# Routed rows and sums of a mixture-of-experts kernel loaded in seven portions to fixed places

**Trace summary.** One profiled execution on the slowest core, in us unless ns is written; L12 is line 12 of the kernel. 1 busy time (PEld: TensorE's weight loads), 2 busy tenths in 40 slices (PEclk: granted clock), 3 DMA queues, 4 the chain that ended last, 5 costly groups with the idle time before them and its releaser, 6 DMA issues. The chain is left out here.

```text
span 340.9 us, 6882 instructions
## 1 busy us (share of the span) xinstructions
PE 293.8 (86%) x2184; PEld 159.6 (47%) x2185; DVE 129.0 (38%) x383; ACT 221.1 (65%) x336; POOL 158.8 (47%) x271
## 2 busy tenths in 40 slices
PE   4998769998999898989899789999997487899970
PEld 2354312222222222223134366765597487899960
DVE  0699300202020110202024564475344233678881
ACT  2254369999999999999998575522544234466620
POOL 5698213434242434347522200277787003567773
PEclk9999569999999999999999989999999877999996
DMA  5489968453939798404000000011533301233200
GB/s 153 163 278 292 330 147 284 118 207 97 261 73 191 29 219 47 106 1 108 1 2 3 0 1 2 13 51 54 95 87 93 79 0 43 61 87 90 59 21 1
DMA packets 43324, 33.65 MB, mean 99 GB/s; under 512 B 12085, under 2 KB 35512, under 8 KB 43299
## 3 DMA queue, kind: packets, MB, share of 16 engines
q1 hardware_dynamic: 41570, 30.28, 36.9%
q0 software_dynamic: 1728, 3.05, 2.7%
HBM read 18.98 MB, written 14.85 MB: 99 GB/s over the span
## 5 line engine op out<-in xcount | busy, mean ns | idle before, releaser
L736 ACT ACTIVATE p_sb<-ps_s 128x1024 f32<-128x1024 f32 (+1 forms) x192 | 139.2, 834 | 14.5 <-PE ps_s L674 12.7
L774 POOL TENSOR_SCALAR_AFFINE_SELECT p_sb<-p_sb 128x256 f32<-128x256 f32 x128 | 50.9, 407 | 89.1 <-ACT p_sb L736 87.8
L648 PE MATMUL ps_pv<-p_sb,v_st 128*32 128x512 f32 (+3 forms) x768 | 83.0, 504 | 5.7 <-DVE o_sb L792 5.7
L674 PE MATMUL ps_s<-qT,kT 56*128 56x512 bf16 (+3 forms) x384 | 53.8, 337 | 7.8 <-ACT p_sb L736 5.8
L674 PEld LDWEIGHTS ps_s<-qT,kT 56*128 56x128 bf16 x384 | 15.1, 93 | 70.2 <-ACT p_sb L736 59.4
L792 DVE COPY o_sb<-ps_pv 128x512 f32<-128x512 f32 x16 | 11.1, 692 | 69.2 <-PE ps_pv L648 68.5
L978 POOL DMA_INDIRECT expert_in<-rows,ex_slot_to x16 | 15.5, 972 | 31.2 <-DVE ex_slot_to L1383 26.6
L648 PEld LDWEIGHTS ps_pv<-p_sb,v_st 128*32 128x32 f32 x768 | 15.4, 109 | 29.5 <-issue 16.0
L1234 ACT ACTIVATE ex_tileT<-ps_xe 128x128 f32<-128x128 f32 x22 | 6.1, 276 | 33.8 <-PE ps_xe L1131 33.8
L1005 POOL TENSOR_TENSOR ex_tile_rstd<-ex_tile_var,half 128x1 f32<-128x1 f32 x22 | 12.4, 566 | 31.3 <-DVE ex_tile_var L1439 31.3
L1248 ACT ACTIVATE ex_w_now<-w_ug 128x1024 f32 x22 | 23.2, 1056 | 5.3 <-issue 5.3
(11 more groups left out here) (151 smaller groups left out, 387.9 us busy)
## 6 DMA issues: line engine op xcount, KB each, us to landing
qT<-q_parts SPq DMA_DIRECT2D x16, 224.0 KB
kT<-k_parts SPq DMA_DIRECT2D x16, 224.0 KB
w_ug<-in_L_ffn_Wu SPq DMA_DIRECT2D x1, 1792.0 KB, 10.2
w_ug<-in_L_ffn_Wg SPq DMA_DIRECT2D x1, 1792.0 KB, 10.4
q_parts<-parts SPq DMA_DIRECT2D x4, 384.0 KB, 3.6
k_parts<-parts SPq DMA_DIRECT2D x4, 384.0 KB, 4.0
ex_x_in<-expert_in SPq DMA_DIRECT2D x22, 64.5 KB, 2.2
ex_sum_in<-sums SPq DMA_DIRECT2D x22, 64.5 KB, 1.8
```

Of the source, the lines that this page charges most:

```text
L648: mm = pe.matmul(ps_pv[h * VW:(h + 1) * VW, q0:QC], m.v_st[b][:, kt, h, :], p_sb[:, j % P_SLOTS, h, q0:QC], start=j in CHUNK_START, stop=j ...
L674: mm = pe.matmul(ps_s[i % S_BUFS][:, h, q0:QC], m.kT[b][rows, pair, kt * P:(kt + 1) * P], m.qT[b][rows, pair, c * QC + q0:(c + 1) * QC], s ...
L736: act.activation(p_sb[:, j % P_SLOTS, 2 * pair:2 * pair + 2, q0:QC], ps_s[i % S_BUFS][:, :, q0:QC], ACT.Exp, scale=SCALE)\
L774: pool.affine_select(out=block_, in_=block_, compare_op=ALU.is_ge, fill=0.0, base=0, pattern=[[0, 2], [1, P]], channel_multiplier=-1)\
```

**Old kernel.**

- time, median of 3 runs: 343.77 us (341.96 to 555.14)
- profiled execution: 342.64 us, span 340.9 us
- busy: PE / PEld / DVE / ACT / POOL: 293.8 / 159.6 / 129.0 / 221.1 / 158.8 us
- mean granted TensorE clock: 0.951
- load of a tile's rows, 64.5 KB x22, issue to landing: median 2.2 us
- load of a tile's sums, 64.5 KB x22: median 1.8 us
- indirect store to `sums`, x16: median 2.9 us
- base store, 256 KB x4: median 2.6 us

**Computes.**

```python
x = L0_attn_x                                    # (2, 1024, 128) f32
x = layernorm(x + attention(x))
probs = softmax(x @ Wr)                          # 8 classes
p, ind = top_1(probs)
acc = 0
for j in range(7):                               # hidden size 512
    acc += ((x @ Wu[j]) * silu(x @ Wg[j])) @ Wd[j] * (ind == j)
out = 2.0 * p * acc + ((x @ Wu_s) * silu(x @ Wg_s)) @ Wd_s
return layernorm(x + out)
```

**Change tried.** All 22 tiles of rows and all 22 tiles of sums get places of their own, in the memory that held the score parts of the attention stage (its data are no longer needed). Rows come in four loads (tiles 0-1, 2-7, 8-14, 15-21) and sums in three (0-3, 4-11, 12-21). SyncE now issues all loads of rows, then base stores 0 and 1, then waits for the scatter of sums, issues all loads of sums, and then base stores 2 and 3. Waits for freed buffers go. TensorE waits only at the first tile of a portion, and its loop over tiles, formerly five turns of four tiles, is written out in full.

```diff
--- before.py
+++ after.py
@@ -53,7 +53,8 @@
 
 SAFE_SCORE = 64.0
 EARLY = NC_Q
-X_BUFS, Y_BUFS, SUM_BUFS, OUT_BUFS = 4, 8, 4, 4
+Y_BUFS, OUT_BUFS = 8, 4
+X_PORTIONS, SUM_PORTIONS = (0, 2, 8, 15, 22), (0, 4, 12, 22)
 ACT_BASE, BASE_STEPS = 2, (1, 3)
 
 
@@ -876,10 +877,14 @@
         ps_tot = ps_x[:, 0:E_ALL]
         attT, xT = sb("attT", [P, 2, QC]), sb("xT", [P, CHUNKS, QC])
         gate, shared_hT = sb("gate", [P, 2, QC]), sb("shared_hT", [P, 2, KB, QC])
-        x_in, tileT = sb("x_in", [P, X_BUFS, C + 1]), sb("tileT", [P, 2, P])
+        tileT = sb("tileT", [P, 2, P])
         hT, w_now = sb("hT", [P, 2, HID]), sb("w_now", [P, 2, 2, HID])
         y_sb = sb("y", [P, Y_BUFS, C])
-        sums, sum_in = sb("sums", [P, NT, C + 1]), sb("sum_in", [P, SUM_BUFS, C + 1])
+        sums = sb("sums", [P, NT, C + 1])
+
+        was_parts = m.parts[:, :, :, :].rearrange("p i s t -> p (i s t)").bitcast(F32)
+        x_in, sum_in = (was_parts[:, k * ROUTED * (C + 1):(k + 1) * ROUTED * (C + 1)]
+                        .rearrange("p (t c) -> p t c", c=C + 1) for k in range(2))
         total, normal = sb("total", [P, 2, C]), sb("normal", [P, OUT_BUFS, C])
         tile_bn, tile_stats = sb("tile_bn", [P, ROUTED, 6]), sb("tile_stats", [P, ROUTED, 2])
         tile_var, tile_rstd = sb("tile_var", [P, ROUTED]), sb("tile_rstd", [P, ROUTED])
@@ -905,9 +910,9 @@
         sh_hidden, sh_down, summed = sem("sh_hidden"), sem("sh_down"), sem("summed")
 
 
-        loaded = [sem(f"loaded{i}") for i in range(X_BUFS)]
+        loaded = [sem(f"loaded{i}") for i in range(len(X_PORTIONS) - 1)]
         returned = [sem(f"returned{i}") for i in range(OUT_BUFS)]
-        sum_loaded = [sem(f"sum_loaded{i}") for i in range(SUM_BUFS)]
+        sum_loaded = [sem(f"sum_loaded{i}") for i in range(len(SUM_PORTIONS) - 1)]
         ids_loaded, ids_ready = sem("ids_loaded"), sem("ids_ready")
         weighted, sums_scattered, base_stored = sem("weighted"), sem("sums_scattered"), sem("base_stored")
         base_var, base_scaled = sem("base_var"), sem("base_scaled")
@@ -922,18 +927,9 @@
         with nc.Block() as block:
             @block.sync
             def _(sp):
-                def load(i):
-                    if i >= X_BUFS:
-                        sp.wait_ge(turned, i - X_BUFS + 1)
-                    sp.dma_start(x_in[:, i % X_BUFS, :], d.rows[i * P:(i + 1) * P, :])\
-                        .then_inc(loaded[i % X_BUFS], 16)
-
-                def load_sum(i):
-
-                    if i >= SUM_BUFS:
-                        sp.wait_ge(totalled, i - SUM_BUFS + 1)
-                    sp.dma_start(sum_in[:, i % SUM_BUFS, :], d.sums[i * P:(i + 1) * P, :])\
-                        .then_inc(sum_loaded[i % SUM_BUFS], 16)
+                def load(dst, src, first, end):
+                    return sp.dma_start(dst[:, first:end, :],
+                                        src[first * P:end * P, :].rearrange("(t p) c -> p t c", p=P))
 
                 def store_base(n):
 
@@ -942,29 +938,20 @@
                     sp.dma_start(d.out[:, chunk, :], m.x[:, chunk, :]).then_inc(base_stored, 16)
 
                 sp.wait_ge(scattered, 16 * NT)
-                for i in range(X_BUFS):
-                    load(i)
-
+                load(x_in, d.rows, 0, X_PORTIONS[1]).then_inc(loaded[0], 16)
                 with nc.allow_non_contiguous_dma(reason="a number per row"):
                     sp.dma_start(ids[:, :].unsqueeze(2),
                                  d.rows[0:SLOTS, C:C + 1].rearrange("(t p) c -> p t c", p=P))\
                         .then_inc(ids_loaded, 16)
+                for k in range(1, len(X_PORTIONS) - 1):
+                    load(x_in, d.rows, X_PORTIONS[k], X_PORTIONS[k + 1]).then_inc(loaded[k], 16)
                 for n in range(ACT_BASE):
                     store_base(n)
-                for k in range(ACT_BASE, CHUNKS):
-                    load(X_BUFS + k - ACT_BASE)
-                    store_base(k)
-                ahead = X_BUFS + CHUNKS - ACT_BASE
-                load(ahead)
                 sp.wait_ge(sums_scattered, 16 * NT)
-                for i in range(SUM_BUFS):
-                    load_sum(i)
-                for i in range(ahead + 1, ROUTED):
-                    load(i)
-                    if i - 3 >= SUM_BUFS:
-                        load_sum(i - 3)
-                for i in range(ROUTED - 3, ROUTED):
-                    load_sum(i)
+                for k in range(len(SUM_PORTIONS) - 1):
+                    load(sum_in, d.sums, SUM_PORTIONS[k], SUM_PORTIONS[k + 1]).then_inc(sum_loaded[k], 16)
+                for n in range(ACT_BASE, CHUNKS):
+                    store_base(n)
                 sp.wait_ge(base_stored, 16 * CHUNKS)
                 for k in range(OUT_BUFS):
                     sp.wait_ge(returned[k], 16 * len(range(k, ROUTED, OUT_BUFS)))
@@ -1125,10 +1112,11 @@
                 def expert_of(reg):
                     return bass.ds(pe.snap(reg, min_val=0, max_val=E_REAL - 1), 1)
 
-                def turn_tile(i, turn, buf):
-                    pe.wait_ge(loaded[buf], 16 * turn + 16)
+                def turn_tile(i):
+                    if i in X_PORTIONS:
+                        pe.wait_ge(loaded[X_PORTIONS.index(i)], 16)
                     pe.wait_ge(tile_copied, i + 1)
-                    pe.transpose(ps_x[:, :], x_in[:, buf, 0:C], m.ident_f[:, :]).then_inc(turned, 1)
+                    pe.transpose(ps_x[:, :], x_in[:, i, 0:C], m.ident_f[:, :]).then_inc(turned, 1)
 
                 def gate_up(i, par, first):
                     pe.wait_ge(tile_copied, i + 2)
@@ -1151,10 +1139,10 @@
                                        start=k == 0, stop=k == KB - 1)
                     mm.then_inc(down_ready, 1)
 
-                def step(i, turn, buf, par, first=False, last=False):
+                def step(i, par, first=False, last=False):
 
                     if not last:
-                        turn_tile(i + 1, turn, buf)
+                        turn_tile(i + 1)
                     gate_up(i, par, first)
                     if not last:
                         pe.reg_load(e_next, expert[0:1, bass.ds(i + 1, 1)])
@@ -1166,16 +1154,14 @@
 
                 pe.wait_ge(experts_ready, 1)
                 pe.reg_load(e_now, expert[0:1, 0:1])
-                turn_tile(0, 0, 0)
+                turn_tile(0)
                 shared_gate_up(BLOCKS - 1)
                 pe.wait_ge(sh_hidden, BLOCKS - 1)
-                step(0, 0, 1, 0, first=True)
+                step(0, 0, first=True)
                 shared_down(CHUNKS - 1)
                 pe.wait_ge(sh_hidden, BLOCKS)
-                with pe.Fori(0, (ROUTED - 2) // X_BUFS) as r:
-                    for k in range(X_BUFS):
-                        step(X_BUFS * r + k + 1, r + (k + 2) // X_BUFS, (k + 2) % X_BUFS, (k + 1) % 2)
-                step(ROUTED - 1, 0, 0, 1, last=True)
+                for i in range(1, ROUTED):
+                    step(i, i % 2, last=i == ROUTED - 1)
                 down(ROUTED - 1, 1)
 
             @block.scalar
@@ -1426,10 +1412,11 @@
 
                 def tile_statistics(i):
 
-                    dve.wait_ge(sum_loaded[i % SUM_BUFS], 16 * (i // SUM_BUFS) + 16)
+                    if i in SUM_PORTIONS:
+                        dve.wait_ge(sum_loaded[SUM_PORTIONS.index(i)], 16)
                     dve.wait_ge(y_copied, i + 2)
                     dve.scalar_tensor_tensor(total[:, i % 2, :], y_sb[:, i % Y_BUFS, :],
-                                             sum_in[:, i % SUM_BUFS, C:C + 1], sum_in[:, i % SUM_BUFS, 0:C],
+                                             sum_in[:, i, C:C + 1], sum_in[:, i, 0:C],
                                              ALU.mult, ALU.add).then_inc(totalled, 1)
                     dve.wait_ge(totalled, i + 1)
                     dve.bn_stats(tile_bn[:, i, :], total[:, i % 2, :]).then_inc(dve_step, 1)
```

**Predicted.** GpSimd's roots and stores bound the end: root 1 at about 277.5 us, plus 20 x 2.18 gives root 21 at 321.1, span end 329.0; with 1.7 us between span and time, 331 us, range 326 to 338.

**Effect.** Change in run time: -4.5%.

The kernel after takes 326.27 us (median of four, 325.01 to 326.75) against 342.87 us (median of four) before. The ratio is 0.9548 with a 95% interval of 0.9505 to 0.959: 4.5% faster. One of the four executions of the kernel before took 555 us and was disturbed; the ratio leaves it out, and the median of the other three is 341.96 us. The profiled execution took 326.59 us, with a span of 324.9 us in place of 340.9 us. The mean granted TensorE clock is 0.968 in place of 0.951.

The account below looks back on a forecast made before the run.

Parts of the forecast that it names:

- the three gaps (9.54 us): TensorE's waits for expert rows, 1.74 + 4.68 + 3.12 us, claimed to go once all rows are requested at about 240 us.
- GpSimd's chain of roots and stores: One reciprocal root and one indirect store per tile on GpSimd, 22 of each, claimed to set the kernel's end.
- root 1: GpSimd's reciprocal root for tile 1, counted from 0; its start was forecast at about 277.5 us, against 283.47 us before.
- The pace from root 1 to root 21: GpSimd's time per tile, 2.18 us read from roots 9 to 21 before; 20 x 2.18 puts root 21 at 321.1 us.
- the tail: The span's end behind GpSimd's last root, 7.9 us as before, putting the span's end at 329.0 us.
- the two base stores behind the sums: Two of four base stores GpSimd awaits, now issued behind all sum loads; claimed to hold root 1 until about 277.5 us.
- VectorE's variance: Tile statistics needed by root 1; TensorE was to reach tile 5 in time for them at about 271 us.
- sums, two stores and landing: Transfers ahead of root 1 from about 266 us: sums about 7.6 us, stores 2.8, landing some 1 to 2 more.
- The rate of the transfer: DMA speed assumed for sums and base stores: 186 KB a microsecond, from two 1408 KB fills each landing in 15.1 us.
- The way to the other side: Portions move at half rate, base stores land at about 290 us, GpSimd idles, TensorE slows: about 352 us; slower 0.04.

**Why the prediction was right.**

The main cause of the gain is the place of the loads in SyncE's in-order stream. Before, the loads of rows stood behind base stores and sum loads that waited for other engines, so TensorE stood still for its rows and the first tiles reached GpSimd late. The timeline of SyncE before, base store 3 with the load of tile 6 behind it, and a load of sums with that of tile 8 behind it:

```profile
267.93 0.37 SPq L942 DMA_DIRECT2D out<-x  x1
268.35 0.50 SPq L928 DMA_DIRECT2D ex_x_in<-expert_in  x1
...
280.55 0.32 SPq L935 DMA_DIRECT2D ex_sum_in<-sums  x1
280.92 0.43 SPq L928 DMA_DIRECT2D ex_x_in<-expert_in  x1
```

TensorE got these two tiles at 271.22 and 282.99 us, some 2 to 3 us behind the issue. Putting that order back into the changed kernel, with the fixed places and the written-out loop kept and the portions of rows cut to suit, took the time to 337.4 us, 0.9933 of the kernel before on the same chip, where the change itself gave 0.955 and 0.959 in two measurements. TensorE then waited three times for rows, 8.3 us in all. Whether the new order would do without the fixed places was not tried. The large portions aren't what makes the gain: with one load a tile and all base stores issued ahead of the sums the kernel took 325.6 us (ratio 0.957), beside 326.6 us (0.959) for the changed kernel on the same chip. Nor is the written-out loop: alone it left the time as it was (340.2 us, ratio 0.9983, 0.9949 to 1.0016).

Point by point, with one term that was right by luck:

- *The loads of rows are late because of their place in the queue, not by their size, and the three gaps (9.54 us) go.* Right. In the trace after, TensorE takes tiles 5 to 8 at 2.79 us each without a wait. The Trainium skill, "DMA: Bandwidth & Descriptors", section "Anatomy of one DMA — SWDGE (gpsimd) path", says of any semaphore wait that it "happens on the issuing sequencer before dispatch"; the trace agrees: with the old order SyncE issued base store 2 at 258.55 us and, right behind it, a load of rows at 258.97 us that waited for nothing of its own.
- *GpSimd's chain of roots and stores sets the end, so what counts is when root 1 starts.* Right. Behind root 1 GpSimd never waits more than 0.77 us for VectorE ahead of a root. The pace from root 1 to root 21 was forecast at 20 x 2.18 = 43.6 us and measured at 43.05 us; the tail at 7.9 us and measured at 7.9 us. The pace was worth much: 49.6 us before, mainly since root 2 then came 5.9 us behind root 1 (2.0 us after).
- *Root 1 waits for the two base stores behind the sums, and starts at 277.5 us.* The mechanism was right: it waits for a base store, which costs about 1.7 us beyond VectorE's variance (forecast for about 271 us, ready at 272.14). It started at 273.96 us, 3.5 us earlier than forecast. The sums were issued at 264.76 us, not at 266, since the part ahead of the first scatter was earlier in that execution: about 1.2 us. The rest is the transfer: 11.5 us were forecast for sums, two stores and landing, and root 1 started 9.2 us behind the issue of the first of these 1931 KB, 210 KB a microsecond: 2.3 us less.
- *The rate of the transfer is that of two fills of 1408 KB that landed in 15.1 us, 186 KB a microsecond.* This reading was wrong, and that the term came out near the measured one was luck. The two fills were not under way together. The timeline of SyncE before has their issues 18 us apart, and the first, with 14.6 us to landing, was over before the second began:

```profile
100.24 0.39 SPq L602 DMA_DIRECT2D expert_in<-zeros  x1
...
118.17 0.39 SPq L611 DMA_DIRECT2D sums<-zeros  x1
```

So each moved 1408 KB in about 15 us, 93 to 96 KB a microsecond, half the rate that was used. By that rate the same sum would have put root 1 at about 288 us and the time at about 341 us, with hardly any gain. The fills were a bad measure for this transfer of 210 KB a microsecond; why they were slower was not tried.

- *The way to the other side: base stores that land at 290 us, with GpSimd idle and TensorE slowed.* It did not happen in the change: the base stores were there by 273.96 us. Its half rate was what the two fills really showed, and its 352 us do not follow from its own terms: root 1 at 290 us, with the forecast pace and tail, gives 343 us, and no term stood for the other 9 us. GpSimd's wait and TensorE's slowing are real, though. With one load a tile in place of the portions the 22 issues of sums took 11.73 us in place of 1.54 us, root 1 waited 9.14 us for the base stores, TensorE stood 6.6 us and fell to the lower clock, and the kernel took 333.1 us; the slowing was not worth 9 us there, since from root 1 to root 21 it took 44.08 us in place of 43.05. So what the portions bring is short issuing ahead of stores that GpSimd needs. The prediction did not price that, since it needed only the case with portions.

The Trainium skill, same page, section "Rules for kernel authors", advises to coalesce many small transfers into a large one. Here it was worth 7 us with two base stores issued behind the sums (333.1 us, ratio 0.9784, against about 326 us, 0.955 and 0.959) and nothing clear with all base stores ahead of them (325.6 us, 0.957, against 324.9 us, 0.955); the measurement decides, and says that what cost time was SyncE's issuing, 0.53 us a load on the mean, ahead of urgent work.

The time came out 4.7 us below the forecast 331 us, 0.3 us above the lower end of its range: 1.2 us by the earlier start, 2.3 us by the transfer and 0.6 us by the pace (43.05 in place of 43.6 us) make the 4.1 us of the span (324.9 in place of 329.0 us). The rest is rounding (329.0 + 1.7 is 330.7) and the difference between the profiled execution (326.59 us) and the median (326.27 us).

**What to carry to other kernels.**

Look in the timeline of the issuing engine for a load that goes out right behind an issue that waited for somebody else: that load was held up by its place, and a buffer of its own lets it go ahead. Sort an in-order stream of issues by when each can start and by who needs it first, and count the time of issuing itself (here 0.53 us a load on the mean) against what stands behind. When a wait goes, ask which wait ends next: here it was a store that had been put behind the freed loads, and moving it too gained about 1 us in the trace, too little for the times to show. And when a rate is read from two transfers, look first whether they ran together.

**What the runs showed of the hardware.**

How long SyncE needed for an issue of sums grew much less than its size. In the kernel after (instructions, issue time in ns least/median/most, first and last start us):

```profile
L931 SPq DMA_DIRECT2D parts<-expert_in x4: 387/679/1560, 238.8 to 242.1; - x4
L931 SPq DMA_DIRECT2D parts<-sums x3: 366/508/582, 264.8 to 265.7; - x3
```

The three loads of sums, of 4, 8 and 10 tiles, took 0.37, 0.51 and 0.58 us to issue; with one load a tile the 22 took 0.43 us in the median and 0.53 us on the mean (11.73 / 22). The loads of rows show that an issue can also take longer, up to 1.56 us; why was not tried.

TensorE's clock was not the same in two executions with the same instructions. Busy time of each engine in one stretch (us, PE, PEld, DVE, ACT, POOL with counts, PEclk, DMA share, GB/s) of the kernel before, and of the kernel after:

```profile
195.00:200.00 5.00, 4.82 (x28) 4.60 (x28) 1.68 (x7) 3.59 (x10) 0.00 (x0) 0.66 0.00 0
```

```profile
195.00:200.00 5.00, 3.81 (x28) 3.12 (x28) 3.03 (x15) 4.35 (x12) 0.00 (x0) 1.00 0.00 0
```

The change doesn't touch this stretch, and TensorE's idle time ahead of it is 0.95 and 0.94 us. Yet in the traced execution of before the clock fell to the lower level (1.2 GHz, granted 0.50 from 196 to 198 us, 1.94 us for eight transposes), and in that of after it stayed at the upper one (2.4 GHz, 1.06 us). In the run with the loop alone written out, whose loads are those of the kernel before, it stayed up too (1.00), as in all other runs of this document. At the start of the stretch the kernel before was 0.23 us behind (195.18 against 194.95 us), at the first scatter 1.41 us. So this stretch, which gave some 1.2 of the 1.4 us ahead of the first scatter, is put down to the execution, not to the change; why the clock fell in that one is open.

With one load a tile TensorE, after 6.64 us without work, ran the next down-projection in 2.07 us in place of 1.06:

```profile
282.81 2.07 PE L1142 MATMUL ps_y<-w_d,ex_hT 128*128 x8 [6.64 <-DVE ex_y L1416]
```

Its granted clock from 282 to 286 us (the columns are those above) was 0.50:

```profile
282.00:286.00 4.00, 3.19 (x15) 3.19 (x16) 3.41 (x12) 0.65 (x2) 3.04 (x4) 0.50 0.10 33
```

So a long wait of TensorE cost its length and a slow stretch behind it. A short one cost only its length: behind the wait of 1.70 us in the run with the loop alone written out eight gate matmuls took 1.06 us, behind that of 4.53 us 1.92.
